# Local node numbers as bytes in the upper half of each kilobyte of the one-hot buffer

### What does this kernel compute?

```python
def gatv2(x, src, dst, wl, bl, wr, br, att, bias):
    xl = (x @ wl + bl).reshape(N, H, C)          # N 12500, H 4, C 32
    xr = (x @ wr + br).reshape(N, H, C)
    e = jax.nn.leaky_relu(xl[src] + xr[dst], NEG_SLOPE)
    alpha = jnp.einsum('ehc,hc->eh', e, att)
    amax = jax.ops.segment_max(alpha, dst, num_segments=N)
    ex = jnp.exp(alpha - amax[dst])
    denom = jax.ops.segment_sum(ex, dst, num_segments=N)
    a = ex / (denom[dst] + 1e-16)
    msg = xl[src] * a[:, :, None]
    return jax.ops.segment_sum(msg, dst, num_segments=N).reshape(N, H * C) + bias

h = gatv2(x, ...);  h = layer_norm(h + ffn(h, ...), ...)   # twice
x = _layernorm(x + h, axis=-1)
```

### What does the change do?

The node numbers are stored as unsigned bytes. They are kept as local number plus one, held between 0 and 129, so that an edge outside the tile matches no partition, and the partition's own number is raised by one to match. A group's numbers (2048 bytes a partition in place of 4096) go into the upper 512 bytes of each kilobyte of the `selT` buffer, in four pieces of 512 bytes a partition; the compare reads bytes from there and writes bf16 over the whole kilobyte.

```diff
-        node_rows = nc.dram_tensor("node_rows", [STEPS, P], BF16).ap()
+        node_rows = nc.dram_tensor("node_rows", [STEPS, P], U8).ap()
...
-        nodes = m["sums"][:, 4 * STEPS:5 * STEPS].bitcast(BF16)[:, 0:STEPS]
+        near = m["sums"][:, 4 * STEPS:5 * STEPS].bitcast(BF16)[:, 0:STEPS]
+        nodes = m["sums"][:, 4 * STEPS:5 * STEPS].bitcast(U8)[:, 2 * STEPS:3 * STEPS]
...
-            link(nc.vector.tensor_copy(m["node"][:, :], step_no[:, 0:1]))
+            link(nc.vector.tensor_scalar(m["node"][:, :], step_no[:, 0:1], 1.0, None, ALU.add))
...
-            link(nc.vector.tensor_scalar(tile_base, tile_of, float(P), None, ALU.mult))
+            link(nc.vector.tensor_scalar(tile_base, tile_of, float(P), -1.0, ALU.mult, ALU.add))
...
-                link(nc.vector.tensor_scalar(nodes[:, c], dst_f[:, c], tile_base[:, k:k + 1], None, ALU.subtract))
+                link(nc.vector.tensor_scalar(near[:, c], dst_f[:, c], tile_base[:, k:k + 1], 0.0, ALU.subtract, ALU.max))
+            link(nc.vector.tensor_scalar(nodes, near, float(P + 1), None, ALU.min))
...
+        nodes = [v.rearrange("p s e -> p (s e)").bitcast(U8).rearrange("p (q w e) -> p q w e", q=NQ, w=2)[:, :, 1, :]
+                 for v in selT]
...
-                sp.dma_start(selT[b].rearrange("p s e -> p (s e)"),
-                             node_rows[bass.ds(g * G, G), :].rearrange("s e -> (s e)").partition_broadcast(P)
+                sp.dma_start(nodes[b], node_rows[bass.ds(g * G, G), :].rearrange("(q k) e -> q (k e)", k=Q)
+                             .partition_broadcast(P)
                              ).then_inc(nodes_in[b], 16)
...
-                rows = selT[b][:, half * (G // 2):(half + 1) * (G // 2), :]
-                nc.vector.tensor_scalar(rows, rows, m["node"][:, 0:1], None, ALU.is_equal).then_inc(selT_made, 1)
+                rows = selT[b][:, half * (G // 2):(half + 1) * (G // 2), :].rearrange("p (q k) e -> p q (k e)", k=Q)
+                nc.vector.tensor_scalar(rows, nodes[b][:, 2 * half:2 * half + 2, :], m["node"][:, 0:1], None, ALU.is_equal).then_inc(selT_made, 1)
```

More of the change, by code:

```diff
@@ L21 @@
 I16 = mybir.dt.int16
+U8 = mybir.dt.uint8
 ALU = mybir.AluOpType
```

### What does the profiler show before the change?

The page is one execution under the profiler, slowest core; times in us unless marked ns, Lnnn a source line. Parts: engine busy times, 40 slices in busy tenths (PEclk is TensorE's granted clock), DMA queues, the critical chain, the costliest instruction groups (busy, mean ns, idle before and its releaser), DMA issues. The chain is left out here.

```text
span 5114.8 us, 151061 instructions
## 1 busy us (share of the span) xinstructions
PE 4082.9 (80%) x46396; PEld 3245.2 (63%) x46396; DVE 3282.4 (64%) x10737; ACT 1720.0 (34%) x3302; POOL 3476.2 (68%) x3462
## 2 busy tenths in 40 slices
PE   3688888888888888887868888888888888888686
PEld 2566666666666666665656666666666666666565
DVE  6566666666666666665765666666666666666588
ACT  1333333333333333332323333333333333333243
POOL 1677777777777777772347777777777777777421
PEclk9789989899989999998988998999899999989899
DMA  3322222222222222220012222222222222222211
GB/s 104 102 80 78 83 79 79 79 82 79 79 79 79 83 79 80 78 74 20 18 42 75 83 80 79 80 79 83 79 79 80 79 83 79 80 80 79 61 44 50
DMA packets 218192, 382.13 MB, mean 75 GB/s; under 512 B 64798, under 2 KB 133803, under 8 KB 217963
## 3 DMA queue, kind: packets, MB, share of 16 engines
q0 software_dynamic: 108912, 226.44, 17.1%
q1 hardware_dynamic: 109052, 153.49, 9.0%
HBM read 359.12 MB, written 20.57 MB: 74 GB/s over the span
## 5 line engine op out<-in xcount | busy, mean ns | idle before, releaser
L522 POOL DMA_INDIRECT work<-xl_table,work x3328 | 3266.9, 982 | 1020.2 <-issue 1002.5
L556 PE MATMUL e_z<-ident,work 128*128 128x128 f32 x3328 | 1124.6, 338 | 455.7 <-issue 330.6
L558 PE MATMUL e_z<-work,xr 128*128 128x128 bf16 x9984 | 1393.3, 255 | 0.0
L789 DVE TENSOR_TENSOR sums<-sums,e_o 128x132 f32 x3328 | 962.8, 289 | 508.5 <-PE e_o L583 203.9
L583 PE MATMUL e_o<-work 128*128 128x132 f32 x6656 | 1077.7, 295 | 185.3 <-DVE sums L789 109.7
L558 PEld LDWEIGHTS e_z<-work,xr 128*128 x9984 | 1080.9, 116 | 174.1 <-issue 0.7
L583 PEld LDWEIGHTS e_o<-work 128*128 128x128 f32 x6656 | 845.1, 190 | 393.0 <-DVE sums L789 378.2
L658 ACT ACTIVATE work<-e_z 128x512 f32<-128x512 f32 x832 | 496.8, 597 | 1624.3 <-PE e_z L558 1447.1
L556 PEld LDWEIGHTS e_z<-ident,work 128*128 128x128 f32 x3328 | 561.6, 169 | 562.7 <-issue 483.6
L570 PE MATMUL e_scores<-work,att 128*32 128x128 f32 x13312 | 563.0, 289 | 0.1
L733 DVE TENSOR_REDUCE work<-e_small 128x80 f32<-128x240 f32 x208 | 84.8, 408 | 745.2 <-PE e_small L608 676.0
(11 more groups left out here) (122 smaller groups left out, 3510.8 us busy)
## 6 DMA issues: line engine op xcount, KB each, us to landing
work<-node_rows SPq DMA_DIRECT2D x208, 512.0 KB
work<-xl_table,work POOLq DMA_INDIRECT x3328
work<-flag_rows SPq DMA_DIRECT2D x832, 16.0 KB
work<-in_xT SPq DMA_DIRECT2D x14, 448.0 KB, 3.5
xl_table<-work POOLq DMA_DIRECT2D x14, 448.0 KB, 3.3
xl_table<-work SPq DMA_DIRECT2D x14, 448.0 KB, 3.0
work<-in_x SPq DMA_DIRECT2D x14, 448.0 KB, 4.1
out<-work SPq DMA_DIRECT2D x14, 448.0 KB, 3.0
```

Source lines behind the costliest of these rows:

```text
L522: nc.gpsimd.indirect_dma_start(out=xg[b][:, s, 0:D], out_offset=None, in_=xl_table, in_offset=bass.IndirectOffsetOnAxis(ap=idx[b][:, s:s + ...
L556: nc.tensor.matmul(zs, xg[b][:, s, 0:D], ident[:, :], is_transpose=True, start=True, stop=False)
L558: last_i = nc.tensor.matmul(zs, m["xr3"][:, bass.ds(tiles[s] + i * D, D)], selT[b][:, s, :], start=False, stop=(i == 2))
L789: nc.vector.tensor_tensor(to, to, o_ps[(c * (G // 2) + s // 2) % 3][:, (s % 2) * W:(s % 2 + 1) * W], ALU.add).then_inc(folded, 1)
```

### How long did it take before?

| | |
|---|---|
| median of 3 runs | 5123.08 us (5121.67 to 5127.96) |
| profiled execution | 5116.49 us, span 5114.8 us |
| PE busy | 4082.9 us (80%) |
| DVE (VectorE) busy | 3282.4 us (64%) |
| ACT (ScalarE) busy | 1720.0 us (34%) |
| POOL (GpSimd) busy | 3476.2 us (68%) |
| granted TensorE clock, mean | 0.903 |
| DMA | 382.13 MB, mean 75 GB/s |

### Faster or slower?

Run time went up by 1.8%.

The changed kernel took 5215.37 us (median, 5211.31 to 5216.37) beside 5124.72 us for the kernel before on the same chip: a ratio of 1.0175, 95% interval 1.0158 to 1.0193. It is slower by about 90 us.

The account below looks back on a forecast made before the run. GpSimd's gathers were taken to bound the edge stages, 20.5 us a group, 4.27 ms in all. Longer compare holds on gathers (18 us) plus preparation (1 us), added to the kernel before, gave 5142 us, range 5108 to 5195.

Parts of the forecast that it names:

- GpSimd's gathers bound the edge stages: Both edge stages: 3328 gathers of 982 ns, each next one 0.30 us later without waiting for work, 4.27 ms in all.
- The byte compare takes about 750 ns, two elements a cycle: VectorE's two compares a group: byte input expected to run like the int32-to-f32 cast, about 750 ns instead of 497.
- The extra VectorE time is taken up by waits: After a group's first compare: VectorE waits 0.45 us a group for TensorE, so the extra 0.25 us fits and is free.
- Fewer bytes moved bring nothing: Node loads: the change halves the node bytes moved, but no engine's work is limited by those bytes.
- The preparation grows by 1 to 2 us: Preparation: the new clamp of the node numbers adds 1 to 2 us, taken as 1 us in the sum.
- The longer hold costs 0.09 us a group, 18 us: Edge stages: a compare holding SBUF twice as long catches more GpSimd gathers; up to 35 us at random phases, 18 us taken.
- VectorE's other instructions have no term in the sum: Edge stages: the forecast cited a two-operand multiply delaying a gather, 1.34 us against 0.98, but priced only the compares.
- The strongest other side: Compares: byte input leaves the two-at-a-time path, blocks no gather, and the longer compare is mostly absorbed; about 5105 us.
- The argument's other branch: Same case, compare of 1.2 to 1.3 us not absorbed: VectorE's path 0.7 us a group longer against 0.34 slack, about 5200 us.

### Why was the prediction wrong in size and right in cause?

The forecast was 5142 us with 5108 to 5195 as range; measured were 5215 us. The way was right and the size was not: 19 us were forecast, 90 came.

**The main cause** is the byte compare's hold on GpSimd. It takes 771 ns where the bf16 compare took 497, and a gather that starts while it runs is held until about 0.62 us after the compare's start. In the trace 305 gathers that began during a compare took 81.8 us beyond their plain time; in the kernel before it was 47 gathers with 5.2 us. These 76.6 us are most of the 93.1 us that the gathers took longer. With the byte compare alone, on the old bf16 loads, the kernel took 5227.5 us beside 5130.1; with the byte loads alone, on a bf16 compare, 5126.1. With the byte compare in a slower form (1272 ns, with a sum output) 415 gathers began during a compare and none was held, and the kernel took 5161.6 us.

The page "SBUF — State Buffer" of the Trainium skill, section "Who interferes with whom", says that VectorE's second SBUF port is shared with GpSimd, that one-source instructions in a two-port mode take it, and that the form that also writes out its accumulator does not. The traces agree: gathers that begin 75 to 150 ns behind a byte compare's start lose 497 ns, and 0 of 416 compares in the accumulator form hold one. The section also says that whoever issues first gets the pair for the whole instruction. For a held gather that is nearly what is seen, its release coming about 0.62 us into a compare of 0.75 us. In the other order the traces differ, and they decide here: the 104 byte compares that began in the first 0.5 us of a gather took 744 ns on average, their plain time, though the gather went on for 0.45 us or more.

Point by point:

- *GpSimd's gathers bound the edge stages.* Right. The idle time before its gathers is 1020.2 us in both kernels, the gathers' own time grew by 93.1 us, and the span by 94.8 us.
- *The byte compare takes about 750 ns, two elements a cycle.* Right: 771 ns; free of other work 745 ns, where the bf16 form takes 480 and the form with a sum output 1272, steps of 265 and 527 ns as four, two and one elements a cycle would give. The page "VectorE: DVE Perf Modes" of the Trainium skill, section "What auto-detection actually checks", gives a one-source instruction two elements a cycle from SBUF to SBUF, with its outermost dimensions even or equal, without asking for 16-bit data; the 745 ns agree.
- *The extra VectorE time is taken up by waits.* Right. Between 500 and 2000 us of the span VectorE's wait for TensorE behind the first compare fell from 32.8 us over 62 waits to 19.5 us over 71, and TensorE waited longer for gathered rows, 36.5 us in place of 24.7. With the byte compare in the form with a sum output, 0.5 us longer still, the kernel took 1.0059 times the time of the one before, and the changed kernel 1.0175 times.
- *Fewer bytes moved bring nothing.* Right: 0.9992 (0.9982 to 1.0001) with the byte loads alone.
- *The preparation grows by 1 to 2 us.* Right: the first gather starts 1.2 us later.
- *The longer hold costs 0.09 us a group, 18 us: 0.16 us (35 us in all) at random positions, and about half of it because the positions are not random.* This step failed. By the traces it costs (81.8 - 5.2) / 208 = 0.37 us a group, 76.6 us. The positions were what it had wrong. At random positions 416 x 497 / 1258 = 164 gathers would begin during a bf16 compare (a gather begins each 1258 ns) and 255 during a byte compare; the traces have 97 and 312. Of the 312, 97 begin 75 to 150 ns behind the compare's start, where random positions would give 25, and each of these loses 0.5 us. I had counted the positions as a discount with nothing to show it. The length of the hold was too small as well, but that alone changes little: it was taken as 0.27 us for bf16 and 0.53 us for bytes, and gathers are let go about 0.35 and 0.62 us after the start of the compare. With the held times as measured, random positions would cost about 0.03 us a bf16 compare and 0.125 us a byte compare, some 39 us for 416 (an estimate from the held times by position, over the 1258 ns).
- *VectorE's other instructions have no term in the sum.* They were left out without a reason. The two-operand multiplies held 374 gathers for 91.0 us in place of 262 for 72.8, another 18.2 us. How much of that the change causes is not shown: with the byte loads alone, at an unchanged time, it was 84.8 us.
- *The strongest other side, that bytes take VectorE off the path that holds GpSimd.* It did not happen in the changed kernel. Where it was forced, with the sum output, the gathers went free of the compares as argued, but the kernel took 5161.6 us beside 5130.1 for the one before: gathers that began during a multiply lost 114.1 us in place of 72.8. The argument's other branch, about 5200 us if the longer compare is not absorbed, put VectorE's longer path at 0.7 us a group. Two compares of 1.2 to 1.3 us are 1.4 to 1.6 us longer than two of 0.5 us, and less the wait of 0.45 us that leaves about 1 us, so by its own sum that branch should have been later still.

What stays open is why 97 compares sit just ahead of a gather, 95 of them the second compare of their group. Since TensorE waits for gathered rows and VectorE for TensorE, VectorE's places may follow the gathers' beat; that was only argued, and a compare moved to another place in the group was not tried.

### What carries over to other kernels?

When GpSimd's own work (here making the descriptors of indirect DMAs) bounds a stage, price a VectorE change by what it does to GpSimd: read GpSimd's mean duration and its undisturbed one, and look which VectorE instruction is running when a long one begins. A VectorE instruction with time to spare can still cost the kernel, and a slower form of it that leaves GpSimd alone can be the better one (here 1.0059 times the time of the kernel before with the 1272 ns form of the byte compare, 1.0175 times with the 771 ns form; the bf16 compare stayed ahead of both). The positions of two engines that wait for each other need not be random, and a random estimate of such collisions can miss on either side (97 gathers for 164 with the bf16 compare, 312 for 255 with the byte compare): count the starts in the trace.

### What was not expected of the hardware?

- A byte compare (771 ns, two elements a cycle) held gathers by up to about 0.5 us; of 415 gathers that began during the accumulating form of the same compare (1272 ns, one element a cycle) none was held.
- A gather that starts from 75 ns ahead of a byte compare to 75 ns behind its start was not delayed (2 ns on average, 8 gathers); one that starts 75 to 150 ns behind it lost 497 ns.
- The hold is not the same both ways: byte compares that began in the first 0.5 us of a gather took their plain time (744 ns, 104 of them), and the 85 that began 0.5 to 0.7 us into one took 865 ns.
- A gather can be held through two VectorE instructions in a row: with the bf16 compare cut in two, 42 gathers were held through two multiplies that follow each other, 31.4 us in all.
- Four pieces of 512 bytes a partition in place of one of 4096 (79,872 packets more) did not slow the gathers: 984 ns against 982.
